# Deformable convolution on one core: corner sums into a buffer of their own, tap pairs per transpose, four tiles per product, and a landing wait on GpSimd

### What does this kernel compute?

```python
x = x + _L3_conv_ref(_gn(x), offset_w, deform_w)

def _L3_conv_ref(x, offset_w, deform_w):
    offset = _conv2d(x, offset_w)              # 18 offsets per pixel
    sy, sx = base_y + off[:, :, 0], base_x + off[:, :, 1]
    y0, x0 = floor(sy), floor(sx)              # ly, lx: the fractions
    p = corner(y0, x0, (1 - ly) * (1 - lx)) + corner(y0, x0 + 1, (1 - ly) * lx)
    p = p + corner(y0 + 1, x0, ly * (1 - lx)) + corner(y0 + 1, x0 + 1, ly * lx)
    y = einsum('bckhw,ock->bohw', p, wk)       # p: patches, 9 taps
    attn = sigmoid(mean(y) + std(y))           # over the pixels of an image
    return y * attn
```

### What was edited?

VectorE weights all nine taps of a tile at once, joins left and right for the upper and the lower row separately, and writes the sum of both into a buffer of its own, `sums`, with a place for each slot. TensorE transposes two taps at a time from there (the ninth tap alone, by a product with the identity), and multiplies up to four tiles in one product; the output takes 128 partitions, 64 for each image of a pair. The statistics and the attention of a pair, now 7 and 1 instructions on 128 partitions instead of 14 and 2 on 64, run during tiles 2 to 4 of the next pair. GpSimd may refill a slot when VectorE has added it up; ahead of slot 0 it also waits until all gathers of slot 6 of the round before have landed. The steps that prepare the next pair move to later tiles (those up to the table) or nearer together. The diff, cut:

```diff
+    MIDDLE = PX_TILES // 2
+    BLOCKS = tuple((t, t + 4) for t in range(0, MIDDLE, 4)) + ((MIDDLE, MIDDLE + 1),) + tuple(
+        (t, t + 4) for t in range(MIDDLE + 1, PX_TILES, 4))
+    DUOS = TAPS // 2
+    FINISH_AT, X3_AT, X3_SUM_AT, STATS_AT, MEANS_AT, MOMENTS_AT, ROOT_AT, SCALE_AT, PAD_AT = 2, 6, 8, 9, 9, 11, 12, 13, 14
...
+        sums = s.sb("sums", [P, SLOTS, TAPS * C])
+        corners = s.sb("corners", [P, 2, (DUOS + 1) * 4 * P])
...
-        big = s.sb("big", [C, 2 * HW])
+        big = s.sb("big", [P, HW])
...
-        BATCHES = ((0, 4), (4, 8), (8, TAPS))
+        vector_ps = ps[:, 5:8, :].rearrange("p b n -> p (b n)")
+        half, weights = vector_ps[:, 0:TAPS * 2 * C], vector_ps[:, TAPS * 2 * C:TAPS * 2 * C + GK * 4]
...
-                        pool.wait_ge(bank_done, (r - 1) * (3 * SLOTS) + (3 * slot + 3))
+                        pool.wait_ge(added, (r - 1) * SLOTS + (slot + 1))
+                        if slot == 0:
+                            pool.wait_ge(gathered[SLOTS - 1], r * (16 * TAPS))
                         pause(pool, index_ready, r * SLOTS + (slot + 1), passed)
                         gather(slot)
...
-                def turn(p, at_tile, between):
-                    t = p * PX_TILES + at_tile
+                def tile(p, at_tile):
+                    n = block_of(at_tile)
                     slot = at_tile % SLOTS
-                    pe.wait_ge(corners_ready, t * 3)
-                    for tap in range(TAPS):
-                        if tap % 4 == 0:
-                            pe.wait_ge(added, t * 3 + (tap // 4 + 1))
-                        mm = pe.transpose(ps[:, TURN[tap // 4], (tap % 4) * P:(tap % 4 + 1) * P],
-                                          g[:, slot, tap * CORNERS:tap * CORNERS + 2 * C], k.ident[:, :])
-                        if tap % 4 == 3 or tap == TAPS - 1:
-                            mm.then_inc(bank_done, 1)
-                    for tap in range(TAPS):
-                        if tap % 4 == 0:
-                            pe.wait_ge(corners_ready, t * 3 + (tap // 4 + 1))
-                        if tap == 0:
-                            pe.wait_ge(out_ready, t)
-                        mm = pe.matmul(ps[0:C, OUT, 0:P], w_d[:, tap, :], corners[:, tap, :],
-                                       start=(tap == 0), stop=(tap == TAPS - 1))
+                    pe.wait_ge(added, p * PX_TILES + (at_tile + 1))
+
+                    need(pe, duos_ready, p * PX_TILES + (at_tile - 1 if at_tile else 0))
+                    for d in range(DUOS):
+                        pe.transpose(ps[:, TURN[at_tile % 2], d * P:(d + 1) * P],
+                                     sums[:, slot, d * P:(d + 1) * P], k.ident[:, :])
+                    if at_tile == BLOCKS[n][0]:
+
+                        need(pe, odd_ready, p * len(BLOCKS) + n)
+                        if at_tile in (0, MIDDLE + 1):
+                            need(pe, out_ready, p * len(BLOCKS) + n)
+                    first = odd_column(at_tile)
+                    pe.matmul(ps[odd_half(n), ODD_OUT, first:first + P], sums[:, slot, DUOS * P:DUOS * P + C],
+                              k.ident[:, :], start=True, stop=True).then_inc(turned, 1)
+
+                def products(p, n):
+                    lo, hi = BLOCKS[n]
+                    copy = corners[:, n % 2, :]
+                    pe.wait_ge(duos_ready, p * PX_TILES + hi)
+                    pe.wait_ge(odd_ready, p * len(BLOCKS) + (n + 1))
+                    need(pe, out_ready, p * len(BLOCKS) + n)
+                    for img in range(2):
+                        first, last = max(lo * P, img * HW), min(hi * P, img * HW + HW)
+                        if first < last:
+                            out = ps[img * C:img * C + C, ODD_OUT, 0:last - first]
+                            for d in range(DUOS + 1):
+                                rows = slice(0, P) if d < DUOS else odd_half(n)
+                                at_column = d * 4 * P + first - lo * P
+                                mm = pe.matmul(out, w_d[rows, d, :], copy[rows, at_column:at_column + last - first],
+                                               start=(d == 0), stop=(d == DUOS))
                     mm.then_inc(out_done, 1)
...
+                def finish(p, part):
+                    c = Chain(dve, final_v, p, 3)
+                    if part == 0:
+                        dve.wait_ge(out_ready, p * len(BLOCKS) + len(BLOCKS))
+                        for j in range(N):
+                            ins = dve.bn_stats(sty[:, 6 * j:6 * j + 6], big[:, chunk(j)])
+                        ins.then_inc(final_v, 1)
+                        pause(dve, final_v, p * 3 + 1, passed)
+                        c.n = 1
+                        c.then(dve.bn_aggr(fin[:, 0:2], sty[:, :]))
+                    elif part == 1:
+                        dve.wait_ge(final_a, p * 2 + 1)
+                        c.n = 2
+                        c.then(dve.tensor_tensor(fin[:, 3:4], fin[:, 0:1], fin[:, 2:3], ALU.add))
+                    else:
+                        dve.wait_ge(final_a, p * 2 + 2)
+                        dve.wait_ge(x3_back, p * 16 + 16)
+                        dve.scalar_tensor_tensor(big[:, :], big[:, :], fin[:, 4:5], x3t[:, :],
+                                                 ALU.mult, ALU.add).then_inc(x3_used, 1)
+
+                def turn(p, at_tile, last):
                     group, slot = divmod(at_tile, SLOTS)
                     r = p * GROUPS + group
                     t = p * PX_TILES + at_tile
                     if slot == 0:
 
-                        dve.tensor_copy(ps[:, WEIGHTS, 0:GK * 4],
-                                        w_now[:, group * GK * 4:(group + 1) * GK * 4]).then_inc(w_loaded, 1)
+                        dve.tensor_copy(weights, w_now[:, group * GK * 4:(group + 1) * GK * 4]).then_inc(w_loaded, 1)
                         dve.wait_ge(w_loaded, r + 1)
                     dve.wait_ge(gathered[slot], r * (16 * TAPS) + 16 * TAPS)
-                    if between or group < GROUPS - 1:
+                    if not last or group < GROUPS - 1:
                         issue(slot, group * GK + (GK + slot * TAPS))
                     sides = g[:, slot, :].rearrange("p (k s n c) -> p k s n c", s=2, n=2, c=C)
-                    w4 = ps[:, WEIGHTS, slot * TAPS * 4:(slot + 1) * TAPS * 4].rearrange(
-                        "p (k s n) -> p k s n", s=2, n=2)
-                    for n, (lo, hi) in enumerate(BATCHES):
-
-                        left = sides[:, lo:hi, 0, :, :]
-                        half = ps[:, HALF, 0:(hi - lo) * 2 * C].rearrange("p (k n c) -> p k n c", n=2, c=C)
-                        spread = lambda side: w4[:, lo:hi, side, :].unsqueeze(3).broadcast_to([P, hi - lo, 2, C])
-                        need(dve, added, t * 3 + n)
-                        dve.tensor_tensor(half, sides[:, lo:hi, 1, :, :], spread(1), ALU.mult).then_inc(weighted, 1)
-                        dve.tensor_tensor(left, left, spread(0), ALU.mult).then_inc(weighted, 1)
-                        dve.wait_ge(weighted, t * 6 + (2 * n + 2))
-                        dve.tensor_tensor(left, left, half, ALU.add).then_inc(added, 1)
-                    if between:
-                        between(p + 1, at_tile)
-
-                def finish(p):
-                    dve.wait_ge(out_ready, p * PX_TILES + PX_TILES)
-                    for j in range(2 * N):
-                        ins = dve.bn_stats(sty[:, 6 * j:6 * j + 6], big[:, j * CH:(j + 1) * CH])
-                    ins.then_inc(final_v, 1)
-                    pause(dve, final_v, p * 3 + 1, passed)
-                    c = Chain(dve, final_v, p, 3)
-                    c.n = 1
-                    dve.bn_aggr(fin[:, 0:2], sty[:, 0:6 * N])
-                    c.then(dve.bn_aggr(fin[:, 2:4], sty[:, 6 * N:12 * N]))
-                    dve.wait_ge(final_a, p * 2 + 1)
-                    c.then(dve.tensor_tensor(fin[:, 6:8], fin[:, 0:4:2], fin[:, 4:6], ALU.add))
-                    dve.wait_ge(final_a, p * 2 + 2)
-                    for b, x3 in enumerate((x3t, tmp)):
-                        dve.wait_ge(x3_back[b], p * 16 + 16)
-                        part = big[:, b * HW:(b + 1) * HW]
-                        dve.scalar_tensor_tensor(part, part, fin[:, 8 + b:9 + b], x3[0:C, :],
-                                                 ALU.mult, ALU.add).then_inc(x3_used, 1)
-                    c.end()
-                    if not isinstance(p, int):
-                        switch(p + 1)
-
-                around(dve, turn, between, lambda p: None, finish)
+                    w4 = weights[:, slot * TAPS * 4:(slot + 1) * TAPS * 4].rearrange("p (k s n) -> p k s n", s=2, n=2)
+                    spread = lambda side: w4[:, :, side, :].unsqueeze(3).broadcast_to([P, TAPS, 2, C])
+                    left, right = sides[:, :, 0, :, :], half.rearrange("p (k n c) -> p k n c", n=2, c=C)
```

(214 more changed lines are left out.)

23 lines of the change are left out of this document (7 added, 16 removed).

### What did one profiled run look like?

The page is one execution under the profiler, slowest core; times in us unless marked ns, Lnnn a source line. Parts: engine busy times, 40 slices in busy tenths (PEclk is TensorE's granted clock), DMA queues, the critical chain, the costliest instruction groups (busy, mean ns, idle before and its releaser), DMA issues.

```text
span 12872.1 us, 154001 instructions
## 1 busy us (share of the span) xinstructions
PE 8694.8 (68%) x51639; PEld 5943.7 (46%) x51639; DVE 6548.9 (51%) x13232; ACT 3010.1 (23%) x5102; POOL 7520.0 (58%) x7657
## 2 busy tenths in 40 slices
PE   6989788898876575656656565665656566565655
PEld 2333344444764454544445454444544444454444
DVE  5655555556324545454554545455454544545444
ACT  3533344444221111111111111111111111111111
POOL 0011222222117777777777777777777777777776
PEclk9999899999987676767767677676767767676766
DMA  3323111111544444443444444344444434444443
GB/s 94 90 77 86 56 54 56 50 60 50 196 126 131 130 116 130 116 140 110 135 130 116 130 118 138 111 135 130 116 130 121 135 110 135 129 116 130 120 114 99
DMA packets 503965, 1436.58 MB, mean 112 GB/s; under 512 B 128980, under 2 KB 234196, under 8 KB 474576
## 3 DMA queue, kind: packets, MB, share of 16 engines
q0 software_dynamic: 353344, 970.88, 26.2%
q1 hardware_dynamic: 150032, 458.00, 11.8%
HBM read 1175.46 MB, written 252.90 MB: 111 GB/s over the span
## 4 chain that ended last, share of the span: by engine, by line
POOL 49%; issue 16%; PE 3%; DVE 1%; DMA 1%; POOLq 1%; ACT 0%; DVEq 0%; SPq 0%; ACTq 0%
POOL e_g L1783 49%; PE e_ps L1889 1%; PE e_ps L1939 1%; DMA e_g<-table_dram,e_index_slots 1%; PE e_ps L1930 1%; DVE e_g L2092 0%; DVE e_g L2090 0%; PE e_ps L1904 0%; POOLq L69 0%; POOLq L1794 0%; PE e_ps L1878 0%; POOLq L70 0%; DMA e_tmp<-l_dram 0%; POOLq L1791 0%; DVE e_sty L2099 0%
## 5 line engine op out<-in xcount | busy, mean ns | idle before, releaser
L1783 POOL DMA_INDIRECT e_g<-table_dram,e_index_slots x7056 | 6825.3, 967 | 2278.2 <-issue 2119.2
L1930 PE MATMUL e_ps<-k_ident,e_g 128*128 128x128 f32 x7056 | 1677.5, 390 | 3559.7 <-DVE e_g L2092 3558.7
L1930 PEld LDWEIGHTS e_ps<-k_ident,e_g 128*128 128x128 f32 x7056 | 1117.5, 192 | 4141.4 <-DVE e_g L2092 3796.3
L1939 PE MATMUL e_ps<-e_corners,e_w_def 128*64 128x128 f32 x14112 | 2685.5, 372 | 13.5
L1939 PEld LDWEIGHTS e_ps<-e_corners,e_w_def 128*64 128x64 f32 x14112 | 2457.8, 199 | 189.9 <-issue 143.3
L1846 ACT ACTIVATE e_corners<-e_ps 128x512 f32<-128x512 f32 (+1 forms) x2352 | 1058.4, 489 | 5129.2 <-PE e_ps L1930 5114.5
L2060 DVE COPY e_index_slots<-e_index_now 128x9 uint32<-128x9 uint32 x784 | 138.1, 177 | 4118.3 <-DMA e_g<-table_dram,e_index_slots 4115.9
L2089 DVE TENSOR_TENSOR e_ps<-e_g,e_ps 128x512 f32<-128x512 f32 (+1 forms) x2352 | 1324.6, 563 | 98.4 <-DMA e_g<-table_dram,e_index_slots 44.2
L2092 DVE TENSOR_TENSOR e_g<-e_g,e_ps 128x512 f32<-128x512 f32 (+1 forms) x2352 | 1302.9, 554 | 81.3
L2090 DVE TENSOR_TENSOR e_g<-e_g,e_ps 128x512 f32<-128x512 f32 (+1 forms) x2352 | 1285.7, 547 | 0.0
L1889 PE MATMUL e_ps<-e_pad,e_w_off 128*64 128x448 f32 x2016 | 785.9, 544 | 0.7 <-ACT e_rt L1806 0.7
(11 more groups left out here) (438 smaller groups left out, 8080.9 us busy)
## 6 DMA issues: line engine op xcount, KB each, us to landing
e_g<-table_dram,e_index_slots POOLq DMA_INDIRECT x7056
table_dram<-e_rt SPq DMA_DIRECT2D x32, 1624.0 KB
a_xt<-x_in SPq DMA_DIRECT2D x16, 1568.0 KB
v_dram<-a_vout SPq DMA_DIRECT2D x32, 784.0 KB, 8.5
b_xt<-v_dram SPq DMA_DIRECT2D x16, 1568.0 KB
v_dram<-b_vout SPq DMA_DIRECT2D x32, 784.0 KB, 7.6
c_v2t<-v_dram SPq DMA_DIRECT2D x16, 1568.0 KB
c_xt<-x_in SPq DMA_DIRECT2D x16, 1568.0 KB, 6.5
```

Of the source, the lines that this page charges most:

```text
L1783: pool.indirect_dma_start(out=g[:, slot, tap * CORNERS:(tap + 1) * CORNERS], out_offset=None, in_=table, in_offset=bass.IndirectOffsetOnAx ...
L1930: mm = pe.transpose(ps[:, TURN[tap // 4], (tap % 4) * P:(tap % 4 + 1) * P], g[:, slot, tap * CORNERS:tap * CORNERS + 2 * C], k.ident[:, :])
L1939: mm = pe.matmul(ps[0:C, OUT, 0:P], w_d[:, tap, :], corners[:, tap, :], start=(tap == 0), stop=(tap == TAPS - 1))
```

### What were the times without the change?

| what | before |
|---|---|
| median of 3 runs | 12877.69 us |
| the profiled execution, its own time / its span | 12874.1 us / 12872.1 us |
| busy share TensorE / VectorE / ScalarE / GpSimd | 68% / 51% / 23% / 58% |
| mean granted TensorE clock | 0.771 of full |
| chain that ended last | GpSimd 49% (all in the gather, line 1783), issue 16%, TensorE 3%, DMA 1%, VectorE 1% |
| GpSimd's gathers, line 1783 | 7056, 6825.3 us busy, 2278.2 us idle ahead of them, 2119.2 us of that "issue" |
| products of the last stage, line 1939 | 14112 instructions, 2685.5 us |
| transposes of the last stage, line 1930 | 7056 instructions, 1677.5 us |
| VectorE's weighting, lines 2089 / 2090 / 2092 | 1324.6 / 1285.7 / 1302.9 us |

### What was predicted before the run?

The prediction took GpSimd's 7056 gathers, one every 1.25 us, to bound the last stage. It summed 12878 + 222 + 35 - 39 to about 13095 us and predicted 13090 us, 80% range 12970 to 13180.

### What happened to the run time?

Slower: a run takes 2.0% more time than it did.

The changed kernel takes 13139.5 us (median of 8 runs, 13135.58 to 13143.12) against 12878.37 us (8 runs, 12872.28 to 12884.69): a ratio of 1.0203, with a 95% interval of 1.0191 to 1.0214, or about 261 us more. The spans of the two profiled executions, 12872.1 and 13140.1 us, differ by 268.0 us, and these 268 us can be found in the trace nearly to the last one.

The account below looks back on a forecast made before the run.

Parts of the forecast that it names:

- 21 start in 25 us: In an undisturbed stretch of the last stage, GpSimd starts 21 gathers in 25 us, one every 1.25 us.
- The wait itself: Ahead of slot 0, GpSimd waits 111 times for the last gather's landing, 2.0 us each, adding 222 us.
- the waking up: GpSimd's restart after a landing ahead of slot 0: the landing's 1.85 us taken as 2.0 us with it.
- The landings under other traffic: Under heavy traffic a landing comes 5 us late; one such case on half of 16 pairs adds about 35 us.
- GpSimd's relief at a pair's end: At a pair's end, halved statistics and attention slow GpSimd less: 2 us per pair, 32 us saved in all.
- The gain at the very end: At the kernel's end, where the 14 statistics took 7.46 us, about 7 us saved.
- The strongest way to no loss: Last stage: lighter pair-end work returns 155 us, wait costs 1.4 us each, 155 us; about 12870 us; within 0.2%: 0.04.

### Why was the prediction right, and where its terms were off?

**The main cause.** The added wait of GpSimd for the landing of the round's last gathers made the kernel slower; the rest of the change, taken together, costs no time. With the wait taken out, the changed kernel took 12853.93 us, 44 us below the 12898.06 us of the kernel before in the same series; with the wait put alone into the kernel before, that one took 13162.17 us, 264 us above. GpSimd's row of gathers sets the time of this stage, one every 1.25 us without a pause, and the wait empties that row 111 times.

**The path was read rightly.** The prediction said that GpSimd's gathers bound the stage, and that most of the work saved on TensorE, ScalarE and VectorE lies off the path. TensorE's transposes and products fell by about 1830 us (4363 to 2530), yet without the wait the whole change is worth 44 us. One reading is off by one without harm: "21 start in 25 us" counts a gather that only reaches into the stretch; 20 start, which is the one per 1.25 us that the prediction goes on with.

**The direction and the size were right.** The forecast was 13090 us in a range of 12970 to 13180; measured were 13139.5. The prediction's added terms came to 218 us, the spans differ by 268 us. Term by term:

- The wait itself was put at 2.0 us x 111 = 222 us. The ordinary gap is 2.67 us, of which 0.30 us were there before: 2.37 x 111 = 263 us. This is the term that was mis-sized most. The landing was right (1.82 us against 1.85); the waking up was not: GpSimd's next gather starts 0.86 us after VectorE starts on the same landing, where 0.15 us had been allowed and the old 0.30 us not set against it.
- The landings under other traffic were put at 35 us, from one landing in the kernel before that was 5 us late, taken to fall on half of the 16 pairs. They cost 14 x (5.57 - 2.67) = 41 us: nearly twice the cases at some 60% of the price each, so it is luck that the size came out. The place was not known either: the old order has no late landing on a round's end, and with the wait put alone into the kernel before all gaps were 2.55 to 2.75 us. The new order puts the output's store and the next pair's loads into tile 4, 12 us ahead of the last gather of a round.
- GpSimd's relief at a pair's end was put at 32 us. The gathers' busy time fell by 38.9 us. The main part is one instruction: the 3.5 us attention product, once on 128 partitions where it was twice on 64, stretches one gather per pair where it stretched two. With it split again into two, and without the landing wait, the kernel took 34.4 us longer. The halved statistics, which the prediction counted in, showed no such effect: of the gathers that lie beside them alone, 90 before and 30 after, none took over 0.96 us. The trace before shows it in the very stretch that the prediction read, the one with 17 gathers in 25 us: all were 0.95 us while the statistics ran, and the two that met the attention product took 4.11 and 3.67 us, the latter beside two copies as well. So the size was near, and half of its reason was wrong.
- The gain at the very end was put at 7 us. From the end of the last gather to the end it took 35.4 us before (12836.73 to 12872.1) and 33.7 us after. The statistics fell from 7.46 to 3.78 us, but the products of the last four tiles now start only when the last one is copied, and took 7.05 us.

The rest, 5.2 us, is the start of the first gather, 3862.42 us before and 3867.64 after; over the traces of the four experiments, changed kernel or not, it lies anywhere from 3859 to 3867 us, so nothing shows that it is the change's.

**The strongest way to no loss fell** in both parts. It wanted the wait to cost only 1.4 us each time, 155 us in all; it cost 304 us. And it wanted the lighter work to give back all 155 us by which the gathers exceeded their undisturbed 945 ns; they gave back 39 us, because other long VectorE instructions, of the preparation, stretch gathers as before (some 70 us in the trace after).

### What carries over to other kernels?

Where one engine issues transfers in an unbroken row and that row sets the time, a wait for its own last transfer costs the whole flight plus the restart each time: here 2.37 us, and 5.27 us beside other transfers. The same wait on a transfer one slot older cost nothing, so, where the order allows it, wait for what has landed long ago, and take the latest landing as the measure: here it came 8.8 us after the transfer's issue had ended, where 1.82 us was usual, and the wait was due after 11.6 us. And ask of a saving on other engines what it does to the row: one VectorE instruction fewer per pair was worth 34 of the 44 us, so 1830 us less of TensorE's work and all the rest were worth about 10 us together.

### What did the runs show of the hardware?

- The row of an indirect DMA in the trace ends before its data are there: 1.82 us before VectorE starts on them. The Trainium skill, Perfetto Trace Analysis, section "DMA Instruction — SWDGE (GPSIMD)", says that such a row ends when the last descriptor is made and not when the data have moved; this trace agrees, with 8080.63 against 8082.45 us.
- GpSimd resumes later than VectorE on the same landing: 0.86 us later in the gap at 8083.31 us, 0.79 to 0.87 us over all 111 gaps, and as much with the wait put alone into the kernel before (8090.61 to 8091.48).
- A long VectorE instruction with two inputs from SBUF held up the gather that began during it: the one that began at 7974.67 us, during the instruction of 7973.76 to 7977.24 us, took 3.39 us and ended 0.82 us after it, and so it was with all 15 of these attention products while gathers ran (0.81 or 0.82 us after). The gather already running when one began was not held up (0.94 or 0.95 us). The weighting and adding of the corners, with one operand in PSUM, left the gathers at 0.95 us. The Trainium skill, GPSIMD Engine Reference, section "1. Specifications", says that GpSimd's SBUF interfaces are contended by VectorE instructions in a 2-port perf mode or with two SBUF inputs; the gathers that two-input instructions stretched in the changed kernel's timeline and in the one with the instruction split, 3.19 to 3.39 us, agree.
- One SBUF input can be enough: 13 gathers of the changed kernel that met only the 1.2 us copy of a pair's weights (128x1764) took 1.40 or 1.41 us and ended 0.81 us after it. In which mode the copy ran, no run here shows.
